# Reordering the fill of an attention loop and its hand-over to an expert loop

## The edit

The early table's constants and intermediate results move to columns of the PSUM bank `p_e` (`weight_v` is a view of it that is written later); the expert's number is now the sum of three comparisons itself. The rows of the first expert tile are loaded ahead of its weights, after the wait for the scatters. The four fills follow the loads of tiles 3 to 6 one by one. TensorE transposes the first expert tile ahead of the last attention output. The late scatters are dealt out over the first expert tiles as 4, 2, 2, 1 in place of 2, 3, 3, 1. The third weight split waits for the first shift.

```diff
+        spread = weight_v.rearrange("p h k -> p (h k)")[0:1, :]
+        early_rows = spread[:, 0:E * EARLY].rearrange("p (e n) -> p e n", e=E)
+        early_segment, early_ends, early_moved, early_shifted = (
+            spread[:, 64 + 16 * i:64 + 16 * i + n] for i, n in enumerate((E, E, E, EARLY)))
...
             expert = expert_of(sp, c, 0)
+            row = first_row_of(sp, c, 0)
+            for u, done in enumerate(scattered):
+                sp.wait_ge(done, 16 * ((EARLY_GROUPS + 1 - u // GT) // 2))
+            ex.load_rows(sp, 0, row)
             load_part(sp, c, dram, 0, expert)
             load_w2(sp, c, dram, 0, expert)
-            for u, done in enumerate(scattered):
-                sp.wait_ge(done, 16 * ((EARLY_GROUPS + 1 - u // GT) // 2))
-            for j in range(2):
-                ex.load_rows(sp, j, first_row_of(sp, c, j))
+            ex.load_rows(sp, 1, first_row_of(sp, c, 1))
...
             sp.wait_ge(fill_set, 1)
-            for e in range(E):
-                row = sp.value_load(fill_i[0:1, e:e + 1], min_val=0, max_val=ALL_ROWS - TILE)
-                sp.dma_start(dram["rows"][bass.ds(row, TILE), :].rearrange("(p i) d -> p i d", p=128),
-                             pad[:]).then_inc(padded, 16)
             for j in range(3, EARLY):
                 ex.load_tile(sp, j, j % 2)
+                e = j - 3
+                if e < E:
+                    row = sp.value_load(fill_i[0:1, e:e + 1], min_val=0, max_val=ALL_ROWS - TILE)
+                    sp.dma_start(dram["rows"][bass.ds(row, TILE), :].rearrange("(p i) d -> p i d", p=128),
+                                 pad[:]).then_inc(padded, 16)
...
+                if i * STEPS + u == N // 128 + OUT_AT:
+                    ex.transposes(pe, 0, 0)
                 output(At(i, u, OUT_AT + 1), True)
...
-            ex.transposes(pe, 0, 0)
             ex.up(pe, 0, 0)
...
                     dve.wait_ge(c["w1_loaded"][e], 48)
+                    if e == 2:
+                        dve.wait_ge(shift_done, 1)
...
                 if part == 0:
-                    dve.wait_ge(iota_set, 8)
                     dve.wait_ge(base_done, EARLY_GROUPS)
                     then(nc.vector.tensor_tensor(complete[:], next_row.unsqueeze(2).broadcast_to([1, E, EARLY]),
-                                                 complete_rows[:], ALU.is_ge))
-                    then(nc.vector.reduce_sum(segment[:, 0:E], complete[:], AX.X))
-                    nc.vector.tensor_scalar(moved[:, 0:E], segment[:, 0:E], -float(TILE), float(REGION), ALU.mult,
+                                                 early_rows, ALU.is_ge))
+                    nc.vector.reduce_sum(segment[:, 0:E], complete[:], AX.X).then_inc(table_step, 1)
+                    done[0] += 1
+                    then(nc.vector.reduce_sum(early_segment, complete[:], AX.X))
+                    nc.vector.tensor_scalar(early_moved, early_segment, -float(TILE), float(REGION), ALU.mult,
                                             ALU.add).then_inc(table_step, 1)
                     done[0] += 1
-                    tiles(E, 0, EARLY)
+                    then(nc.vector.tensor_tensor(upto[:, 0:E, 0:E], until[:, 0:E, 0:E],
+                                                 early_segment.unsqueeze(1).broadcast_to([1, E, E]), ALU.mult))
+                    then(nc.vector.reduce_sum(early_ends, upto[:, 0:E, 0:E], AX.X))
+                    then(nc.vector.tensor_tensor(
+                        ended[:, 0:EARLY, 0:E], index[:, 0:EARLY].unsqueeze(2).broadcast_to([1, EARLY, E]),
+                        early_ends.unsqueeze(1).broadcast_to([1, EARLY, E]), ALU.is_ge))
                 if part == 1:
-                    entries(E - 1, 0, EARLY, early_done)
+                    n = E - 1
+                    with nc.allow_low_precision(reason="sums of whole numbers below 2^24"):
+                        nc.vector.tensor_reduce(expert_i[:, 0:EARLY], ended[:, 0:EARLY, 0:n], AX.X,
+                                                ALU.add).then_inc(early_done, 1)
+                    then(nc.vector.tensor_tensor(
+                        ended_t[:, 0:EARLY, 0:n], ended[:, 0:EARLY, 0:n],
+                        early_moved[:, 0:n].unsqueeze(1).broadcast_to([1, EARLY, n]), ALU.mult))
+                    then(nc.vector.reduce_sum(early_shifted, ended_t[:, 0:EARLY, 0:n], AX.X))
+                    nc.vector.scalar_tensor_tensor(out=row_i[:, 0:EARLY], in0=index[:, 0:EARLY],
+                                                   scalar=float(TILE), in1=early_shifted, op0=ALU.mult,
+                                                   op1=ALU.add).then_inc(early_done, 1)
...
-            dve.wait_ge(order_set, E)
+            dve.wait_ge(iota_set, 8)
+            nc.vector.tensor_copy(early_rows, complete_rows[:]).then_inc(order_set, 1)
+            dve.wait_ge(order_set, E + 1)
...
-            late = {0: range(SCATTERED, N // 128 - GT), 1: range(N // 128 - GT, N // 128 - 4),
-                    2: range(N // 128 - 4, N // 128 - 1), 3: range(N // 128 - 1, N // 128)}
+            late = {0: range(SCATTERED, N // 128 - 5), 1: range(N // 128 - 5, N // 128 - 3),
+                    2: range(N // 128 - 3, N // 128 - 1), 3: range(N // 128 - 1, N // 128)}
```

## The program it belongs to

```python
# x: 64 images -> 64*196 = 12544 tokens, 768 inputs each; D = 192
h = patches @ W.T + b
h = h + attention(layernorm(h))       # q, k, v of 12 heads x 2 x 8
xt = layernorm(h)
expert = argmax(softmax(xt @ gate_w + gate_b - gate_center))
out_all[e] = gelu(xt @ w1[e] + b1[e]) @ w2[e] + b2[e]     # hidden 768, 4 experts
out = h + out_all[expert of the token]
```

## Where the time went without the edit

| | before |
|---|---|
| median of 3 runs | 1219.43 us (1215.57 to 1219.84) |
| profiled execution | 1219.7 us, span 1217.9 us |
| TensorE, VectorE, GpSimd, ScalarE busy | 93%, 75%, 71%, 52% of the span |
| expert rows, two loads a tile, issue to landing (median) | 3.3 and 3.1 us |
| w_part (1536 KB), w (675 KB), issue to landing (median) | 6.6 and 3.9 us |
| first q/k product (line 700) | starts at 48.83 us, VectorE idle for 8.12 us before it |
| inverse deviation and shift of the second pair (lines 931, 942) | 0.70 and 0.20 us |
| first up-projection (line 1285) | starts at 772.33 us |

### Its profile

The page is one execution under the profiler, slowest core; times in us unless marked ns, Lnnn a source line. Parts: engine busy times, 40 slices in busy tenths (PEclk is TensorE's granted clock), DMA queues, the critical chain, the costliest instruction groups (busy, mean ns, idle before and its releaser), DMA issues.

```text
span 1217.9 us, 23950 instructions
## 1 busy us (share of the span) xinstructions
PE 1127.9 (93%) x7728; PEld 1099.5 (90%) x7728; DVE 910.2 (75%) x1278; ACT 632.0 (52%) x2007; POOL 867.1 (71%) x854
## 2 busy tenths in 40 slices
PE   4789999999999999999999986789999999999995
PEld 4689999999999999999999976689999999999995
DVE  2799999999999999999999998544444444444441
ACT  0457666666666666666666662332434334343331
POOL 1267899999999999999999997464544545444452
PEclk9999999999999999999999998899999999999998
DMA  8982031230221203202030002685777777777770
GB/s 251 369 159 91 1 105 37 82 108 15 105 63 60 105 14 109 103 17 104 15 108 15 15 17 98 227 301 199 240 254 249 258 259 231 250 248 260 255 234 4
DMA packets 71637, 171.68 MB, mean 141 GB/s; under 512 B 23710, under 2 KB 45546, under 8 KB 66432
## 3 DMA queue, kind: packets, MB, share of 16 engines
q1 hardware_dynamic: 61664, 151.07, 38.2%
q0 software_dynamic: 9888, 19.54, 4.6%
HBM read 142.64 MB, written 31.68 MB: 143 GB/s over the span
## 4 chain that ended last, share of the span: by engine, by line
POOL 48%; PE 35%; DVE 7%; issue 5%; DMA 1%; ACT 1%; SPq 0%; POOLq 0%; DVEq 0%; ACTq 0%
POOL area L962 31%; PE at_p_e L1299 8%; PE at_p_rank L1299 8%; POOL rows L995 6%; PE at_p_o L1285 4%; PE at_p_xT L1285 4%; PE at_p_qkv L1285 3%; PE at_p_yT L1285 3%; POOL at_rstd L931 3%; POOL at_weight L952 2%; DVE at_qk_prod L700 2%; DVE at_score L731 2%; POOL at_rstd_h L931 1%; PE at_p_h L517 1%; PE at_p_h L1273 1%
## 5 line engine op out<-in xcount | busy, mean ns | idle before, releaser
L962 POOL TENSOR_TENSOR area<-at_weight,at_qv 128x1536 f32<-128x1536 f32 x192 | 431.2, 2268 | 3.8
L700 DVE TENSOR_TENSOR at_qk_prod<-at_qv,at_p_qkv 128x2304 f32<-128x2304 f32 x98 | 249.8, 2549 | 13.3 <-ACT at_qv L676 8.1
L731 DVE TENSOR_REDUCE at_score<-at_qk_prod 128x288 f32<-128x2304 f32 x98 | 249.7, 2548 | 1.3
L1180 POOL DMA_INDIRECT out<-w_split,experts_token x108 | 109.4, 1013 | 173.9 <-DVE w_split L1233 161.3
L517 PE MATMUL at_p_h<-WT,x_sb 128*128 128x196 f32 x1176 | 216.3, 335 | 4.3 <-PEq L137 2.9
L539 PE MATMUL at_p_yT<-ident,area 128*128 128x128 f32 x1710 | 204.4, 274 | 6.3 <-POOL area L962 6.2
L517 PEld LDWEIGHTS at_p_h<-WT,x_sb 128*128 128x128 f32 x1176 | 196.8, 194 | 5.2 <-issue 2.9
L539 PEld LDWEIGHTS at_p_yT<-ident,area 128*128 128x128 f32 x1710 | 189.9, 141 | 7.5 <-POOL area L962 7.4
L557 PE MATMUL at_p_qkv<-at_w_qkv,at_xT 128*128 128x288 f32 x980 | 153.1, 302 | 26.9 <-DVE at_qk_prod L700 24.6
L557 PEld LDWEIGHTS at_p_qkv<-at_w_qkv,at_xT 128*128 128x128 f32 x980 | 132.6, 188 | 37.8 <-issue 35.9
L995 POOL DMA_INDIRECT rows<-area,at_slot x98 | 102.8, 1049 | 19.7 <-issue 10.6
(11 more groups left out here) (184 smaller groups left out, 2080.2 us busy)
## 6 DMA issues: line engine op xcount, KB each, us to landing
w_part<-w_part SPq DMA_DIRECT2D x36, 1536.0 KB, 6.6
x_sb<-xT SPq DMA_DIRECT2D x84, 448.0 KB, 6.1
w<-w_rows SPq DMA_DIRECT2D x36, 675.0 KB, 3.9
w_split<-rows SPq DMA_DIRECT2D x36, 288.0 KB, 3.3
w_split<-rows SPq DMA_DIRECT2D x36, 103.5 KB, 3.1
w_part<-w_split SPq DMA_DIRECT2D x2, 1536.0 KB, 14.5
w_part<-area SPq DMA_DIRECT2D x2, 1536.0 KB, 19.0
w_rows<-w SPq DMA_DIRECT2D x4, 576.0 KB, 17.0
```

The costliest lines, as they stand in the source:

```text
L700: nc.vector.tensor_tensor(qk_prod[:], q.broadcast_to([128, HEADS, HEADS, DV]), k, ALU.mult).then_inc(qk_done, 1)
L731: nc.vector.reduce_sum(score[t.parity][:, t.two * HEADS:(t.two + 1) * HEADS] .rearrange("p h k s -> p (h k s)"), qk_prod[:].rearrange("p ( ...
L962: last = nc.gpsimd.tensor_tensor(piece.rearrange("p (k h d) -> p k h d", k=HEADS, h=h1 - h0), w[:, :, h0:h1].broadcast_to(shape), v.unsque ...
L1180: nc.gpsimd.indirect_dma_start(self.out, bass.IndirectOffsetOnAxis(ap=self.token[u][:, i:i + 1], axis=0), self.y_out[u][:, i, :], None, bo ...
```

## Timing with the edit

New time over old: 0.988, so faster.

The changed kernel takes 1204.22 us (median of 4 runs, 1202.94 to 1205.49) against 1219.26 for the kernel before on the same chip: a ratio of 0.988, 95% interval 0.986 to 0.990, or 15 us less. The profiled execution took 1203.5 us, with a span of 1201.8 against 1217.9.

What follows compares the result with a forecast made beforehand. VectorE was taken to set the pace between the loop's fill and the hand-over, TensorE in the expert loop, so savings at either end reach the kernel's end. 4 + 8 + 2 = 14 us off 1219.4 gave 1205.5 us, range 1198 to 1213.

Steps and rivals of the forecast that it cites:

- the hand-over: Attention to experts: earlier table and earlier expert rows bring the first up-projection about 8 us before its 772.33.
- The start, 4 us: Attention loop's fill: with the third weight split held back, the shift ends some 3.9 us earlier; about 4 us gained.
- The first comparison, 4.54 us down to about 0.2: Early table's first operation: with one operand in PSUM it takes about 0.2 us instead of 4.54.
- Where the table counts: Hand-over: the table and VectorE's last values come about 4 us earlier; the rows still wait for the scatter issued at 748.74.
- The rows ahead of 2.2 MB of weights: First expert rows, before issued at 754.59 behind weights: issue near 752.5, landing near 757, first up-projection about 8 us earlier.
- After the hand-over, 2 us: Expert loop, w2 load for the fourth tile and TensorE's 2.76 us stand: spread fills, fewer scatters give back about 2 us.
- The rival, transposes that hold the last output behind late rows: Hand-over: rows land near 764, transposes hold the last output some 5 us, weight store delays GpSimd; about 1223 us; slower: 0.02.

Runs made afterwards that it cites:

- run 6: Not a run label: in "the slow products run 6 to 8 matmuls in 2 us", "run" is a verb and 6 to 8 counts matmuls.

## Afterwards

### Why the prediction came out

The kernel went from 1219.3 to 1204.2 us, 15 us faster; 1205.5 was predicted as 4 + 8 + 2 us less, for the start, the hand-over and the stretch after it. The main cause is the hand-over from attention to experts: the first up-projection comes 7.6 us sooner after the first comparison of the early table (20.61 instead of 28.24 us). Two changes share this evenly. With the loads ordered as before, the first expert's weights ahead of its rows, and the transposes behind the last attention output, the distance was 24.44 us; with the constants of the table back in SBUF it was 24.41; so each brings 3.8 us, by one trace each (in the four traces that have both changes, the distance is 20.5 to 21.7 us). By the times the order is the costliest part: put back alone, with the transposes still ahead, the kernel took 1212.0 us, a ratio of 0.994 (0.992 to 0.996) in place of 0.988.

Each of the three places was foreseen and gained; that the sum came out so close is in part luck: the last term was nearly three times as large as forecast, some 1.0 us was lost again between the three stretches, and the first gain comes only in some executions.

- *The start, 4 us: right in size, wrong on the way.* Forecast: with the third weight split held back, GpSimd's inverse deviation and shift run unstretched, the first shift ends 3.9 us earlier, and the start follows. (The two operations alone make 3.4 us; the one ahead of them, 0.68 and 0.19 us, makes the rest.) The shift did end 3.8 us earlier, the first q/k product came 3.8 us earlier, and with the wait taken out again the kernel took 1207.6 us. But only 2.3 us of the shift's gain reached TensorE's transposes, because ScalarE first worked off the next patch tile. The other part went with TensorE's clock. Before, TensorE had stood 4.4 us ahead of these transposes, the clock granted between 42 and 44 us was 0.50, and the patch product took 3.46 us; after, it stood 2.15 us, the clock was 1.00 and the product took 2.16. Without the wait it stood 4.49 us, was granted 0.50, and took 3.43. A short stand alone doesn't secure this: in three of six profiled executions with the wait the clock fell there all the same (the last section has them), and the start was then hardly earlier.
- *The first comparison, 4.54 us down to about 0.2: right.* It takes 0.17 with one operand in PSUM, and 4.53 when its constants alone were put back into SBUF, ending each time as GpSimd's multiply ended. The Trainium skill, page "SBUF — State Buffer", section "Who interferes with whom", says that a VectorE instruction with two SBUF inputs contends with a GpSimd instruction that reads SBUF, over a pair of ports that it calls an exclusive lock. The traces agree, with 4.54 and 4.53 against 0.17 us.
- *Where the table counts: the forecast had the sum, not the path.* It had the table and VectorE's last values come earlier together, and the rows with them. The table itself is off the path once the rows lead: after it SyncE waits another 2.5 us for the scatters. With the constants in SBUF the rows landed 1.5 us later, but the up-projection 3.8 us later and the kernel took 1207.4 us, because the late values delay the last attention output, behind which ScalarE's first copy for the experts stands.
- *The rows ahead of 2.2 MB of weights: right, and for one more reason.* Forecast: issue near 752.5, landing near 757, up-projection 8 us earlier than 772.33, with the start's 4 us counted apart. Measured: 748.1, 753.3 and 761.1; with the 3.6 us added back by which the start had moved all of it, 751.7, 756.9 and 764.7. The forecast saw the rows queue behind the weights, where their load took 8.86 us in the kernel before. With the table early, the weights go out earlier and do something that it didn't see: they delay the scatters for which the rows wait. With the weights ahead, the rows were issued 7.3 and 7.0 us (two runs) after the last of these scatters instead of 3.0; the load itself then took some 4 us. The Trainium skill, page "DMA: Bandwidth & Descriptors", section "Queues, rings and completion order", says that each DMA engine goes round between the queues that have work, packet by packet. A scatter that takes longer beside a load on another queue fits that; no run here shows single packets.
- *After the hand-over, 2 us: the term that was mis-sized.* Forecast: spread fills and fewer scatters per tile give back most of one stand of TensorE. The stretch from the third to the sixth expert tile shrank by 5.7 us in the traces. There were three stands, 5.31 us together, of which 1.49 are left; with the fills put back they made 3.48, with fills and scatters 5.24. The rest is clock: the longest stand, 2.76 us, had been followed by 12 matmuls at 3.80 instead of 2.12 us, at a granted clock of 0.50. These slow matmuls came back with the fills alone, but not with fills and scatters, and the times of those two runs are the same (ratios 0.9915 and 0.9911), so only the traces tell the parts' shares.
- *The rival, transposes that hold the last output behind late rows: real, but not met, and priced too high.* In the changed kernel the rows land early enough, and the last output starts 0.4 us after its copy is ready. With the rows made late by the old order of loads, TensorE stood 6.25 us and the up-projection came 27.35 us after the comparison; with the transposes behind the output as well, 24.44. So the transposes ahead then cost 2.9 us, and the kernel took 1212.0 us (ratio 0.994), not the forecast's 1223; its rows landed 17.0 us after the comparison, not the 20.3 of the kernel before. What the transposes ahead gain when the rows are early, no run shows.

The parts don't add up by the times: put back one at a time, start, fills, order and table cost 3.4, 4.9, 7.8 and 3.2 us by the medians, 19.2 together, against the 15 of the whole. These medians carry an uncertainty of 2 to 3 us each, and only the order's ratio lies clear of that of the whole change; for the other three the traces carry the argument. The order's 7.8 also holds the 2.9 us that the transposes ahead make of late rows.

### What to carry to other kernels

At a hand-over, order the loads by what the first waiting engine needs, and look also at what the transfers already in flight must finish: here large loads sent ahead of a small one held up the very stores that the small one waits for. A tiny VectorE operation that takes microseconds is a reason to look at which of its operands lie in SBUF while GpSimd is busy there, and moving one operand to PSUM was a cheap cure here (4.54 to 0.17 us). Where an engine works in program order, ask of each operation moved forward what it holds behind it when its data is late.

### What the runs showed of the hardware

- One VectorE operation of 1 x 32 elements took 4.54 us beside two GpSimd multiplies in a row (4.46 us together): it ended as the second ended, not between the two. In the other direction GpSimd's 128 x 2 power took 2.57 us, through a VectorE subtraction and the masking behind it; without VectorE's splits beside it, it took 0.73.
- The start moves by 3 to 4.4 us between executions of kernels that hold the third split back. In three of the six profiled ones the second patch product took 3.93 to 4.20 us, in the others 2.26, with the same wait of some 0.74 us ahead of it and a granted clock of 1.00 on record between 32 and 34 us in either case. In those three the granted clock then fell to between 0.53 and 0.68 from 42 to 44 us, and the first q/k product started at 48.0 to 49.3 us, against 44.9 to 45.05 in the others. The two kernels without the wait had the quick second product and started at 48.8 and 48.9. The record alone doesn't prove full speed there: the first patch product took 4.26 us under a recorded 1.00, in the kernel before too, and the slow products run 6 to 8 matmuls in 2 us, about as many as the 8 that the kernel before ran at a recorded 0.50 from 42 to 44 us. What makes the second product slow in some executions is open; it may be part of what spreads the times of one kernel (1206.2 to 1212.7 us with the table's constants in SBUF).
- The 12 matmuls that took 3.80 us behind the 2.76 us stand of the kernel before ran while the granted clock was 0.50, half of full speed (820 to 823 us). A stand of 2.81 us in the run with fills and scatters put back was followed by 2.12 us at 1.00, one of 1.88 us in the run with the fills alone put back by 3.79 us at 0.51. The length of the stand alone did not decide it.
